# Loads issued further ahead, one-time work spread between the first batches, and new per-engine orders with filler products in a fused adaLN, attention and expert block

### What is the reference?

```python
x: (16, 512, 128)   c: (16, 128)   wmod: (128, 768)   8 experts, top 2
mod = (silu(c) @ wmod).reshape(16, 6, 1, -1);  sa, ca, ga, sb, cb, gb = mod[:, 0..5]
ga, gb = sign(ga) * max(|ga|, 0.25), sign(gb) * max(|gb|, 0.25)
h = layernorm(x) * (1 + ca) + sa
q, k, v = h @ Wq.T + bq, h @ Wk.T + bk, h @ Wv.T + bv          # 16 heads of 8
q, k = softmax(q, over the 8 of a head), softmax(k, over the 512 tokens)
o = q @ (k.T @ v) per head;  o = layernorm(o) * ln_g + ln_b
x = x + ga * (o @ Wo.T + bo)
h = layernorm(x) * (1 + cb) + sb
p = softmax(h @ router_w);  top_p, top_e = top_k(p, 2)
s = sum over the 2 chosen: u = gelu(h @ w_in[e] + b_in[e]);  top_p * (u @ w_out[e] + b_out[e])
x = x + gb * s
```

### What does the change do?

- `sync`: x is loaded up to five batches ahead, with four semaphores in turn; half of the weights are issued from ScalarE's queue. The attention gates are stored ahead of the experts' weights, and spread in two transfers (the first 2 batches, then the other 14). The 16 small loads of `b_out` come after these. The gate rows' four spreads of a batch become four separate steps in the queue.
- One-time work is cut into small functions, called between the first batches' work; the waits for it move to its first use (`if n == 0`).
- Each engine has a new order: written out call by call for the first and last batches, and a new `step(b)` between. Attention now runs three to four batches ahead of the experts instead of two to three.
- `keep_clock`: a product of two constants, whose result nothing reads, 15 calls in TensorE's first stretch.

```diff
@@ sync
+            load_x(0)
+            for j, wt in ((0, Wq), (1, Wv)):
...
-            load_x(1)
-            load_experts()              # with the 16 loads of b_out
-            load_x(2)
-            spread_mod_gates()          # store, wait, spread 16 batches
-            load_x(3)
-            spread_moe_gates()
-            for b in range(-5, NB):
-                step(b)
+            load_x(1)
+            load_x(2)
+            store_mod_gates()
+            load_x(3)
+            spread_first_gates()        # gates[:, 0:2]
+            load_experts()
+            load_expert_bias()
+            store_moe_gates()
+            for b in range(-1, 9):
+                step(b)
...
             def step(b):
+                load_x(b + 5)
+                if b == -1:
+                    spread_later_gates()     # gates[:, 2:16]
+                if has(b):
+                    spread_gates(b, 3)
+                store_gates(b + 1)
+                spread_gates(b + 1, 0)
+                spread_gates(b + 1, 1)
+                if has(b):
+                    store_out(b)
+                if b == -1:
+                    spread_moe_gates()
+                spread_gates(b + 1, 2)
@@ tensor
+            def keep_clock():
+                pe.wait_ge(s["siluT_ready"], 1)
+                pe.wait_ge(s["wmod_loaded"], DMA)
+                mm(pH[:, 0, 0:2 * P], ident[:, :], wmod_sb[:, 0:2, :].rearrange("p a c -> p (a c)"), start=True, stop=True)
...
             def step(b):
+                combine(b, 1)
+                ek_back(b + 3)
+                hidden(b, 7)
+                combine(b, 2)
+                combine(b, 3)
+                hidden(b + 1, 0)
+                if has(b + 4):
+                    hT(b + 4)
+                gate_turn(b + 1)
+                combine(b, 4)
+                hidden(b + 1, 1)
+                state(b + 3)
+                combine(b, 5)
+                combine(b, 6)
+                state_weights(b + 3)
+                q_turn(b + 3)
+                combine(b, 7)
+                if has(b + 4):
+                    kT(b + 4)
+                hidden(b + 1, 2)
+                attend_centred(b + 3)
+                hidden(b + 1, 3)
+                h2T(b + 2)
+                hidden(b + 1, 4)
+                moe_bias(b + 1)
+                hidden(b + 1, 5)
+                if has(b + 4):
+                    qv(b + 4)
+                attend_project(b + 3)
+                logits(b + 2)
+                combine(b + 1, 0)
+                hidden(b + 1, 6)
+
+            turn_weights()
+            modulation()
+            hT(0)
+            gain_centred()
+            residual_gates()
+            keep_clock()
+            keep_clock()
+            keep_clock()
+            kT(0)
+            qv(0)
+            keep_clock()
...
+            keep_clock()
+            h2T(0)
+            qv(2)
+            logits(0)
+            ek_back(2)
+            attend_project(1)
+            hidden(0, 0)
+            hT(3)
...
+            for b in range(3, 13):
                 step(b)
+            combine(13, 1)
+            hidden(13, 7)
...
+            combine(15, 7)
```

More of the change, by code:

```diff
@@ L193, in adaln_block @@
             "row_stored mm1_done gelu_done v_done vp_done bias_done mm2_done yg_ready out_ready stored"
-        ).split() + [f"part{j}_{half}" for j in range(PARTS) for half in range(2)]}
+        ).split() + [f"part{j}_{half}" for j in range(PARTS) for half in range(2)] + [f"x{i}_loaded" for i in range(XS)]}
         def w(eng, name, value):
@@ L270, in spread_gates @@
                     w(sp, *weighed(n - 2, e))
[L271 to L275, removed]
-            def step(b):
-                if b + 5 > 3 and has(b + 5):
-                    load_x(b + 5)
+                es = slice(j * NE // PARTS, (j + 1) * NE // PARTS)
@@ L389, in step @@
                     residual2(b)
[L390 to L402, removed]
+                if has(b + 5):
+                    rstd_L(b + 5)
@@ new lines, in _ @@
+            masks()
+            rstd_L(0)
+            h_low(0)
+            rstd_L(1)
+            gated_weight(0)
+            h_low(1)
+            gated_weight(1)
+            gated_const(0)
+            rstd_L(2)
+            rstd_O(0)
+            rstd_L(3)
+            h_low(2)
+            rstd_B(0)
+            expert_low()
+            gated_const(1)
+            gated_const(2)
+            h2_low(0)
+            rstd_O(1)
+            gated_const(3)
+            rstd_L(4)
+            gated_weight(2)
@@ new lines, in _ @@
+            h_low(3)
+            rstd_B(1)
+            rstd_O(2)
+            weigh(0, 1)
+            weigh(0, 3)
+            h2_low(1)
+            weigh(0, 5)
+            gated_weight(3)
+            h_low(4)
+            rstd_B(2)
+            residual2(0)
+            rstd_L(5)
+            gated_weight(4)
+            weigh(1, 1)
+            h2_low(2)
+            rstd_O(3)
+            weigh(1, 3)
+            gated_const(4)
+            gated_const(5)
+            weigh(1, 5)
+            rstd_B(3)
@@ new lines, in _ @@
+            h_low(5)
+            rstd_L(6)
+            residual2(1)
+            weigh(2, 1)
+            gated_weight(5)
+            weigh(2, 3)
+            rstd_O(4)
+            weigh(2, 5)
+            h2_low(3)
+            rstd_B(4)
+            rstd_L(7)
+            h_low(6)
+            residual2(2)
+            weigh(3, 1)
+            h2_low(4)
+            weigh(3, 3)
+            rstd_O(5)
+            gated_weight(6)
+            gated_const(6)
+            gated_const(7)
+            weigh(3, 5)
@@ new lines, in _ @@
+            rstd_B(5)
+            h_low(7)
+            residual2(3)
+            weigh(4, 1)
+            rstd_L(8)
+            weigh(4, 3)
+            gated_weight(7)
+            h2_low(5)
+            rstd_O(6)
+            weigh(4, 5)
+            gated_const(8)
+            rstd_B(6)
+            h_low(8)
+            gated_weight(8)
+            rstd_L(9)
+            weigh(5, 1)
+            residual2(4)
+            h2_low(6)
+            rstd_O(7)
+            weigh(5, 3)
+            weigh(5, 5)
@@ new lines, in _ @@
+            h_low(9)
+            rstd_B(7)
+            residual2(5)
+            rstd_L(10)
+            weigh(6, 1)
+            weigh(6, 3)
+            h2_low(7)
+            rstd_O(8)
+            weigh(6, 5)
+            gated_weight(9)
+            h_low(10)
+            gated_weight(10)
+            rstd_B(8)
+            residual2(6)
+            rstd_L(11)
+            gated_const(9)
+            rstd_O(9)
+            weigh(7, 1)
+            h2_low(8)
+            weigh(7, 3)
+            gated_const(10)
@@ new lines, in _ @@
+            weigh(7, 5)
+            h_low(11)
+            rstd_B(9)
+            rstd_L(12)
+            residual2(7)
+            weigh(8, 1)
+            h2_low(9)
+            weigh(8, 3)
+            rstd_O(10)
+            gated_weight(11)
+            weigh(8, 5)
+            h_low(12)
+            gated_weight(12)
+            rstd_B(10)
+            residual2(8)
+            rstd_L(13)
+            rstd_O(11)
+            weigh(9, 1)
+            h2_low(10)
+            gated_const(11)
@@ L403, in _ @@
+            weigh(13, 5)
+            residual2(12)
+            rstd_B(15)
+            residual2(13)
+            for b in range(14, 24):
                 step(b)
@@ L535, in step @@
[L535 to L544, removed]
-                step(b)
+                h2_evac(b + 1)
+                ln1_apply(b + 4)
+                gelu(b, 4)
+                gelu(b, 5)
+                exp_k(b + 3)
+                exp_router(b + 1)
@@ new lines, in _ @@
+            h_evac(0)
+            ln1_apply(1)
+            exp_k(0)
+            exp_q(0)
+            ek_evac(0)
+            h_evac(1)
+            qT_evac(0)
+            sw_evac(0)
+            out_square(0)
+            exp_k(1)
+            ln1_apply(2)
+            ek_evac(1)
+            exp_q(1)
+            h_evac(2)
+            ln1_apply(3)
+            expert_high()
+            qT_evac(1)
+            sw_evac(1)
+            ln2_apply(0)
+            out_square(1)
+            h2_evac(0)
@@ new lines, in _ @@
+            exp_k(2)
+            ek_evac(2)
+            exp_q(2)
+            exp_router(0)
+            gelu(0, 0)
+            h_evac(3)
+            gateT_evac(0)
+            gelu(0, 1)
+            gelu(0, 2)
+            gelu(0, 3)
+            sw_evac(2)
+            qT_evac(2)
+            ln2_apply(1)
+            out_square(2)
+            for b in range(0, 10):
+                step(b)
+            h2_evac(11)
+            gelu(10, 4)
+            gelu(10, 5)
+            exp_k(13)
@@ L549, in _ @@
             mm = pe.matmul
[L551 to L558, removed]
@@ new lines, in _ @@
+            hidden(0, 1)
+            state(2)
+            hidden(0, 2)
+            gate_turn(0)
+            state_weights(2)
+            hidden(0, 3)
```

(273 more changed lines are left out.)

655 lines of the change are left out of this document (445 added, 210 removed).

### Where does the old version spend its time?

The page is one execution under the profiler, slowest core; times in us unless marked ns, Lnnn a source line. Parts: engine busy times, 40 slices in busy tenths (PEclk is TensorE's granted clock), DMA queues, the critical chain, the costliest instruction groups (busy, mean ns, idle before and its releaser), DMA issues.

```text
span 391.1 us, 8091 instructions
## 1 busy us (share of the span) xinstructions
PE 362.9 (93%) x2502; PEld 327.3 (84%) x2502; DVE 282.5 (72%) x1060; ACT 278.5 (71%) x502; POOL 216.8 (55%) x221
## 2 busy tenths in 40 slices
PE   3657789999999999999999999999999999999995
PEld 3446679889999999899899999898998999988875
DVE  2665586787777888878877778788788787786432
ACT  3333679688787969696887879696969878675740
POOL 2315447373938466483838384664837383754543
PEclk9966579999999999999999999999999999999999
DMA  5570051240706071321606070605224150605061
GB/s 182 151 297 2 0 173 73 80 193 24 247 5 242 29 225 47 157 115 41 231 33 241 3 244 27 240 32 168 106 104 169 38 208 3 217 28 216 32 227 41
DMA packets 18817, 47.83 MB, mean 122 GB/s; under 512 B 2571, under 2 KB 6102, under 8 KB 18518
## 3 DMA queue, kind: packets, MB, share of 16 engines
q1 hardware_dynamic: 18576, 46.90, 33.3%
q10 hardware_dynamic: 198, 0.41, 0.3%
HBM read 42.82 MB, written 4.48 MB: 121 GB/s over the span
## 4 chain that ended last, share of the span: by engine, by line
PE 66%; DVE 9%; issue 6%; DMA 6%; POOL 5%; SPq 4%; ACT 2%; POOLq 0%; DVEq 0%; ACTq 0%
PE pY L684 19%; PE pH L672 6%; PE pH L674 6%; PE pH L673 6%; PE pB L661 4%; PE pQV L641 4%; PE pC L629 4%; PE pC L648 3%; POOL v L355 2%; DVE qn L876 2%; DMA gate_bc<-route_scratch 2%; DMA gates<-gate_scratch 2%; SPq L236 2%; DVE elg_cut L934 2%; PE pA L588 2%
## 5 line engine op out<-in xcount | busy, mean ns | idle before, releaser
L684 PE MATMUL pY<-wout,v 128*128 128x128 f32 x1024 | 128.7, 277 | 1.0 <-DVE v L958 0.7
L684 PEld LDWEIGHTS pY<-wout,v 128*128 128x128 f32 x1024 | 121.7, 193 | 2.2 <-DVE v L958 1.1
L502 ACT ACTIVATE u<-pH,cols 128x512 f32<-128x512 f32 x128 | 86.4, 689 | 49.5 <-PE pH L674 42.8
L344 POOL TENSOR_TENSOR rstd_o<-ve_o,neg_half 128x4 f32<-128x4 f32 x16 | 22.0, 1376 | 104.3 <-DVE ve_o L895 104.3
L958 DVE TENSOR_TENSOR v<-u,gate_bc 128x512 f32<-128x512 f32 x80 | 68.6, 860 | 7.0 <-DMA gate_bc<-route_scratch 3.7
L355 POOL TENSOR_TENSOR v<-u,gate_bc 128x512 f32<-128x512 f32 x48 | 63.7, 1329 | 9.0 <-DMA gate_bc<-route_scratch 9.0
L672 PE MATMUL pH<-h_hi,win_hi 128*128 128x512 f32 x128 | 54.9, 429 | 1.4 <-ACT u L502 1.4
L673 PE MATMUL pH<-h_hi,win_lo 128*128 128x512 f32 x128 | 50.6, 395 | 0.0
L674 PE MATMUL pH<-h_lo,win_hi 128*128 128x512 f32 x128 | 50.5, 394 | 0.0
L349 POOL TENSOR_TENSOR h_lo<-h,h_hi 128x512 fp32r<-128x512 f32 x16 | 22.5, 1405 | 20.2 <-ACT h_hi L440 20.2
L452 ACT ACTIVATE xn<-x_all,nmr,rstd 128x128 f32<-128x128 f32 x64 | 26.2, 482 | 4.5 <-POOL nmr L372 4.5
(11 more groups left out here) (151 smaller groups left out, 781.5 us busy)
## 6 DMA issues: line engine op xcount, KB each, us to landing
gate_bc<-route_scratch SPq DMA_DIRECT2D x64, 512.0 KB, 5.7
x_all<-in_L_attn_x SPq DMA_DIRECT2D x16, 256.0 KB, 6.9
out<-x_all SPq DMA_DIRECT2D x16, 256.0 KB, 2.0
gates<-gate_scratch SPq DMA_DIRECT2D x1, 2048.0 KB, 7.1
gb_bc<-gb_scratch SPq DMA_DIRECT2D x1, 1024.0 KB, 4.6
route_scratch<-gateT SPq DMA_DIRECT2D x64, 4.0 KB
win<-in_L_ffn_w_in SPq DMA_DIRECT2D x1, 512.0 KB, 5.6
wout<-in_L_ffn_w_out SPq DMA_DIRECT2D x1, 512.0 KB, 6.9
```

Source lines behind the costliest of these rows:

```text
L344: pool.tensor_tensor(rstd_o[:, :], ve_o[:, :], neg_half[:, :], ALU.pow).then_inc(s["rstdo_ready"], 1)
L502: act.activation(u[:, e % U, :], pH[:, e % 2, :], ACT.Gelu_apprx_tanh, bias=cols[:, e:e + 1]).then_inc(s["gelu_done"], 1)
L684: i = mm(pY[:, t * P:(t + 1) * P], v[:, e % U, t * P:(t + 1) * P], wout[:, e, :], start=False, stop=(e == NE - 1), skip_group_check=True)
```

### How fast was the old version?

| | before |
|---|---|
| median of 3 runs | 392.75 us (391.49 to 393.89) |
| profiled execution, its own time | 392.8 us |
| its span in the profile | 391.1 us |
| mean granted TensorE clock | 0.965 |
| TensorE matmuls busy | 362.9 us (93%) |
| VectorE busy | 282.5 us (72%) |
| ScalarE busy | 278.5 us (71%) |
| GpSimd busy | 216.8 us (55%) |
| chain that ended last, TensorE's share | 66% |

### What happened to the run time?

New time over old: 0.9517, so faster.

| | before | after |
|---|---|---|
| median | 392.54 us (391.49 to 393.89, 4 runs) | 373.49 us (373.32 to 374.83, 4 runs) |
| ratio, 95% interval | 1 | 0.9517 (0.949 to 0.9544) |
| span of the profiled execution | 391.1 us | 373.0 us |
| mean granted TensorE clock | 0.965 | 1.0 |
| TensorE busy | 362.9 us | 354.6 us, fillers included |

What follows compares the result with a forecast made beforehand. TensorE was taken to bound the kernel. 10 us of idle time less 3 us of fillers, plus 8 us of slow clock, made 15 us: 392.75 - 15 = 377.5 us, rounded, range 369 to 386.

Steps and rivals of the forecast that it cites:

- TensorE bounds the kernel, and the start has the most to win: Whole kernel: TensorE busy 49.78 of 50 us between 100 and 150 us; about 20 us lost between 20 and 60 us.
- 15 us from the start: First stretch: 7 us of net idle time plus 8 us of slow clock come back, all on the path.
- 10 us of idle time: TensorE between 20 and 60 us: idles together 10.5 us, of which 10 us was expected back.
- 3 us for fillers in the way: First stretch: 15 fillers of 0.6 us take 9 us, mostly of waiting time; 3 us deducted for those in the way.
- 8 us of slow clock: Between 20 and 60 us: granted clock of 0.65 to 0.67 costs about 10 us; 8 us should come back.
- The first expert product: End of the start: should begin near 42 us instead of 52.25, with attention work of batches 1 and 2 behind it.
- the first transposes: Batch 0: they start at 12.00 us behind the one-time products and can go some 3 us earlier.
- Fillers hold the clock: First stretch: filler products of about 0.6 us, 15 in all, should hold TensorE's clock, mostly in waiting time.
- Gates 5 us sooner, on the path: Start: attention gates, spread until 24.3 us, should land about 5 us sooner through an earlier first part of an eighth.
- Nothing to win inside a full batch, and none at the end: Full batches: a new order has next to nothing to win; end: no gain, the last batch still waits for gate rows.
- The strongest way to be slower: Full batches: TensorE waits for a gate row or VectorE, 1.5 us in 13 batches, about 397 us; chance of slower 0.04.

### Why was the prediction right in its time and where its sum was off?

The forecast was 377.5 us, a gain of 15 us, with a range of 369 to 386 us. The kernel took 373.49 us, a gain of 19.05 us. The main cause is the new order of the work, with loads issued further ahead: with no fillers and with the old order of the first transfers it still took 378.35 us, 13.9 us less than before.

- **TensorE bounds the kernel, and the start has the most to win: right.** With the new start, but with the old order of engines and DMA queue from batch 3 on, the kernel took 380.2 us. So 12.0 us come from the start. About half of it shows at once (the bias product of batch 4 starts at 138.4 us instead of 145.1) and the other half at the end, where the attention work done ahead is missing: 246.0 us from that product to the end before the change, 240.0 us in this run.
- **15 us from the start: the way right, the sizes mixed.** It was 12.0. The forecast had 10 us of idle time, less 3 us for fillers in the way, and 8 us of slow clock. Between 20 and 60 us TensorE's idle time fell by 6.4 us, from 10.5 to 4.1, so this term was too large; seven fillers ran in these holes, each 0.43 us from its start to the next product's and not the 0.6 us that a profile draws, 3.0 us in all. Of the slow clock about 10 us came back: TensorE had been busy 29.54 us at a granted clock of 0.66, which is 19.5 us at full clock (an estimate from the windows, as the ends of products are modelled). The first expert product was forecast near 42 us and started at 43.10, the first transposes some 3 us earlier and started 2 us earlier (10.05 instead of 12.00 us).
- **Fillers hold the clock: right, but only a part of what the clock gave back is theirs.** With the fillers the granted clock is 1.00 in this stretch. Without them it was 0.83 in the 20s and 0.68 in the 30s of microseconds, 0.87 from 20 to 60 us (0.66 before the change), and the kernel took 378.34 us: net of the time that they take, the fillers are worth 4.9 us (4.2 by the ratios), and the forecast had 8 - 3 = 5. The rest came back through the denser order itself. In the old order 15 fillers brought only 0.6 us, as TensorE then waited 2.9 us for the gated weights and 1.9 us for ScalarE instead, and the clock still fell to 0.58 in the 40s.
- **Gates 5 us sooner, on the path: wrong in size and place.** They were stored 1 us later than before (15.85 instead of 14.86 us), as VectorE writes them later in the new order, and were in use some 2.5 us sooner (21.94 instead of 24.39 us). TensorE waited for VectorE's normalised q until 23.35 us anyway. With the old order of the first transfers the kernel took 374.68 us, at most 1.2 us more, and not clear of noise.
- **Nothing to win inside a full batch, and none at the end: wrong. This is the step of the sum that failed.** It read "busy 49.78 of 50 us" as a full engine. Seven batches with the same products took 147.7 us instead of 150.2, at the same clock. With the old orders from batch 3 on they took 150.1 again, the end 3.1 us more, and the whole kernel 6.7 us more (5.4 us by the traces). Part of the 2.5 us was waits that the drawn ends of products covered. In each full batch of the kernel before, TensorE turned the gates right behind the four transposes of q and started that product 0.71 us after them, where 0.43 us is enough: in one of them it started at 243.17 us, just after VectorE had ended the gates at 243.11, and so in all seven. In the same way the router's product started at 237.45 us, just after ScalarE had ended its input at 237.41, 0.51 us behind four other transposes. With only the turning of the gates moved one product back, most batches took 21.2 us instead of 21.45, though two batches gave some of it back and the whole gained about 1 us, not clear of noise. Most batches of the new kernel take 20.97 us, so about half of the gain in a batch is this wait. The rest is spread over several neighbours, and no run takes it apart.
- **The strongest way to be slower, a wait for gate rows in each batch, did not come about in the change, but it is real:** with the old engine order under the new DMA queue, two of a batch's four gate transfers stood behind a late output store, batches took 24 to 25 us and the kernel 399.34 us. That the gate transfers are four separate steps is not itself a gain: issued at once again, 373.15 us.

Start 12.0 and full batches with the end 6.7 us make 18.7 of the 19 us; the fillers' 4.9 and the transfers' 0 to 1.2 us are part of the first. The forecast of 377.5 us (392.75 - 15 is 377.75 exactly) came within 4 us in part by luck: a start that was 3 us too large stood beside 6.7 us that it did not have at all. Two things were not tested by themselves: attention one more batch ahead, and half of the weights issued from ScalarE's queue.

### What carries over to other kernels?

A bounding engine that is 99% busy by the profile can still be packed more tightly: compare the start-to-start time of the same group of products in front of different neighbours, look whether another engine ends the input just before a product starts, and count a batch from one product to the same product of the next batch. The same number of fillers brought 4.9 us in one order and 0.6 us in the other, so look first at what each wait would turn into at full clock. And reorder the DMA queue together with the engines: a transfer that waits for late data holds up every one behind it.

### What did the runs show of the hardware?

In these profiles the granted clock is no witness for the first microseconds. It reads 1.00 from the start in both kernels, but four transposes took 1.09 us at 10.05 us and 0.63 us at 20.74 us in the kernel after, and in the kernel before the same four took 1.11 us at 12.00 us, as long as under a recorded clock of 0.50 (1.06 us at 51.54 us). So part of the first microseconds ran at the low level, and the mean of 0.965 leaves that out.

The modelled end of a product can cover a real wait. In the seven full batches of the kernel before, the profile lists no wait of TensorE at all, and yet one product in each batch started 0.28 us late, within 0.06 us of the end of the result of VectorE that it needs.
